# The down product of a quantized feed-forward turned to channels on partitions, with its scales applied out of PSUM

**Profiler page.** How to read it: one execution, slowest core, us unless ns; L and a number is a source line. 1 busy time by engine, 2 the same in 40 slices (tenths; PEclk the granted TensorE clock), 3 DMA queues, 4 the chain that set the end, 5 groups by cost and what they waited for, 6 DMA issues and landing times.

```text
span 1882.7 us, 22113 instructions
## 1 busy us (share of the span) xinstructions
PE 1793.6 (95%) x8060; PEld 1429.3 (76%) x8060; DVE 918.4 (49%) x1511; ACT 578.1 (31%) x1242; POOL 568.7 (30%) x721
## 2 busy tenths in 40 slices
PE   6773899999999999999999999999999999999997
PEld 2342788888887888888887888888888788888886
DVE  3666454453555555454645545464544535353511
ACT  3442414233241513333141423324142313131311
POOL 2242324233242323223232322324242323232323
PEclk9986899999999999999999999999999999999999
DMA  7422121221302222220311321031211111111110
GB/s 212 132 91 78 35 95 62 78 68 43 103 34 73 79 79 68 77 69 34 102 45 62 101 79 56 34 107 40 96 62 56 62 56 62 51 62 50 62 40 23
DMA packets 78669, 132.73 MB, mean 71 GB/s; under 512 B 15704, under 2 KB 16216, under 8 KB 78560
## 3 DMA queue, kind: packets, MB, share of 16 engines
q1 hardware_dynamic: 76832, 128.16, 20.9%
q10 hardware_dynamic: 1728, 3.15, 0.5%
HBM read 80.94 MB, written 50.34 MB: 70 GB/s over the span
## 4 chain that ended last, share of the span: by engine, by line
PE 89%; DVE 5%; ACT 2%; issue 1%; SPq 1%; POOL 1%; DMA 1%; POOLq 0%; DVEq 0%; ACTq 0%
PE gate_ps L1218 17%; PE up_ps L1218 17%; PE y_ps L1235 16%; PE up_ps L1223 8%; PE gate_ps L1223 8%; PE y_ps L1239 8%; PE bank L1167 5%; PE bank L1172 2%; PE bank L1158 2%; PE bank L1189 1%; PE bank L1196 1%; PE bank L1150 1%; DVE two L888 1%; PE gate_ps L1261 1%; DVE raw L1063 1%
## 5 line engine op out<-in xcount | busy, mean ns | idle before, releaser
L538 POOL TENSOR_TENSOR h<-silu_up,h 128x512 fp32r<-128x512 f32 x176 | 236.0, 1341 | 1055.9 <-PE y_ps L1239 1055.9
L1218 PE MATMUL gate_ps<-ffn_x,gu_w 128*128 128x512 f32 x1408 | 360.3, 398 | 2.8 <-ACT ffn_x L658 2.4
L1235 PE MATMUL y_ps<-dn_w,h 128*128 128x512 f32 x1408 | 361.3, 399 | 0.0
L1218 PE MATMUL up_ps<-ffn_x,gu_w 128*128 128x512 f32 x1408 | 351.1, 392 | 0.0
L1218 PEld LDWEIGHTS up_ps<-ffn_x,gu_w 128*128 128x128 f32 x1408 | 264.4, 188 | 57.6
L1218 PEld LDWEIGHTS gate_ps<-ffn_x,gu_w 128*128 128x128 f32 x1408 | 260.0, 189 | 57.7 <-issue 2.8
L1235 PEld LDWEIGHTS y_ps<-dn_w,h 128*128 128x128 f32 x1408 | 259.7, 189 | 52.1
L675 ACT ACTIVATE h<-silu_up 128x512 fp32r<-128x512 f32 x176 | 111.3, 633 | 537.6 <-DVE silu_up L962 537.6
L956 DVE SCALAR_TENSOR_TENSOR silu_up<-gate_ps,silu_up 128x512 f32<-128x512 f32 x176 | 121.0, 687 | 246.8 <-ACT silu_up L666 245.8
L666 ACT ACTIVATE silu_up<-gate_ps 128x512 f32<-128x512 f32 x176 | 105.4, 599 | 398.4 <-PE gate_ps L1223 397.4
L962 DVE SCALAR_TENSOR_TENSOR silu_up<-up_ps,silu_up 128x512 f32<-128x512 f32 x176 | 121.6, 691 | 165.1 <-PE up_ps L1223 162.0
(11 more groups left out here) (116 smaller groups left out, 1798.7 us busy)
## 6 DMA issues: line engine op xcount, KB each, us to landing
ug_scratch<-ugo SPq DMA_DIRECT2D x64, 256.0 KB, 3.2
chan<-ug_scratch SPq DMA_DIRECT2D x64, 256.0 KB, 4.3
xb<-in_L_attn_u_dram SPq DMA_DIRECT2D x64, 256.0 KB, 3.2
xnew_scratch<-xb SPq DMA_DIRECT2D x64, 256.0 KB, 2.9
rows<-in_L_attn_u_dram SPq DMA_DIRECT2D x52, 256.0 KB, 5.7
xb<-xnew_scratch SPq DMA_DIRECT2D x32, 256.0 KB, 2.6
two<-xnew_scratch SPq DMA_DIRECT2D x32, 256.0 KB, 2.7
out_dram<-xb SPq DMA_DIRECT2D x32, 256.0 KB, 2.0
```

Source lines behind the costliest of these rows:

```text
L538: nc.gpsimd.tensor_tensor(H2[:, :], S[:, i % 2, :], H1[:, i % 2, :].bitcast(F32), ALU.subtract).then_inc(S_["h2_ok"], 1)
L1218: nc.tensor.matmul(dst[:, :], w[:, k, col:col + P], X1[:, k, :], start=(k == 0 and w is W1), stop=False)
L1235: nc.tensor.matmul(yps[s][:, :], H1[:, i % 2, P * s:P * (s + 1)], v[:, i, :], start=(i == 0 and v is V1), stop=False)
```

**Old kernel.**

| | before |
|---|---|
| median of 3 runs (lowest to highest) | 1883.36 us (1882.82 to 1884.52) |
| the profiled execution: time, span | 1884.44 us, 1882.7 us |
| TensorE busy, products and transposes | 1793.6 us (95%), 8060 |
| VectorE, ScalarE, GpSimd busy | 918.4, 578.1, 568.7 us (49%, 31%, 30%) |
| chain of work that ended last, share of TensorE | 89% |
| TensorE busy from 300 to 500 us | 200.0 of 200 us, granted clock 1.00 |
| TensorE busy from 100 to 200 us (prologue) | 53.96 of 100 us, granted clock 0.73 |

**Reference program.**

```python
mod = (silu(c) @ wmod).reshape(4, 6, 1, 512)            # sa, ca, ga, sb, cb, gb for each batch
h = layernorm(x) * (1 + ca) + sa                        # x: 4 x 2048 x 512, float32
g = sigmoid(h @ gate_w.T + gate_b); u_g = h * g
s = running sum along time of b * u_g with decay tanh(a)
x = x + ga * (c * s + d_eff * u_g)                      # d_eff from the mean of u_g over time
h = layernorm(x) * (1 + cb) + sb
gate, up = h @ w_gu.T                                   # 512 -> 2 x 1408, 4-bit weights, a scale per 128 inputs
y = (silu(gate) * up) @ w_down.T                        # 1408 -> 512, 4-bit weights, a scale per 128 inputs and output
x = x + gb * (y / sqrt(mean(y * y) + 1e-6))
```

**Change tried.** The weights become the stationary operand of the down product and the activations the moving one, so that a result has output channels on partitions and 512 tokens along the free axis. The weights are kept without their scale, as exact values, in one copy; a chunk then takes 8 products (4 blocks of channels with H1, the same 4 with H2). The scale of a chunk and channel is applied when the four banks are read: chunk 0 by ScalarE, later chunks by VectorE (three banks, scaled and added to the sum in SBUF in one operation) and by ScalarE and GpSimd (the fourth). The finished sum is transposed back to rows by 16 transposes of 128 x 128 (out_T), in chunk 0 of the next tile, where the normalization and the output of a tile now follow as well. H2 gets a second buffer, the pieces of the other tiles move by a chunk or so, xT and hT2 are transposed by channel block, norm_rows of the attention half runs a tile earlier in chunk 9, and one multiplication of the scan moves from VectorE to ScalarE. The core of the diff, engines in the order GpSimd, ScalarE, VectorE, TensorE:

```diff
-        V1 = sb("dn_w1", [P, NCH, D], F32R)
-        V2 = sb("dn_w2", [P, NCH, D], F32R)
+        V = sb("dn_w", [P, NCH, D], F32R)
+        acc = sb("y_acc", [P, DC, TOK], F32)
+        part = sb("y_part", [P, 2, TOK], F32)
+        yo = sb("y_out", [P, NSUB, D], F32)
...
+            def add_part(n, i):
+
+                t = by_pool(n, i)
+                pool.wait_ge(S_["acc_a"], by_act(n, i, 3))
+                if i > 1:
+                    pool.wait_ge(S_["acc_p"], t - 1)
+                nc.gpsimd.tensor_tensor(acc[:, 3, :], part[:, t % 2, :], acc[:, 3, :],
+                                        ALU.add).then_inc(S_["acc_p"], 1)
...
+            def step(n, with_a, with_p, with_next):
                 for i in range(NCH):
+                    if i == 0 and n:
+                        add_part(n - 1, NCH - 2)
+                        add_part(n - 1, NCH - 1)
+                    if i >= 3:
+                        add_part(n, i - 2)
+                    if with_next and i == 9:
+                        rstd_a(n + TPB + 1, 0)
+                        rstd_a(n + TPB + 1, 1)
+                    if i == 1 and n:
+                        for s in range(NSUB):
+                            final(n - 1, s)
+                        for s in range(NSUB):
+                            add_out(n - 1, s)
                     chunk_h2(n, i)
...
+            def scan_mul(r, e):
+
+                act.wait_ge(S_["p_scan"], 4 * r + e + 1)
+                act.wait_ge(S_["coef_ok"], bt_of(r) + 1)
+                nc.scalar.activation(chan[:, e, :], chan[:, e, :], ACT.Copy,
+                                     scale=coef[:, 1, e:e + 1]).then_inc(S_["p_mul"], 1)
...
+            def evict(n, i):
+
+                q = NCH * n + i
                 if i == 0:
                     act.wait_ge(S_["y_mm"], START + 4 * n)
+                    for c_ in range(DC):
+                        act.wait_ge(S_["d_mm"], 4 * q + c_ + 1)
+                        nc.scalar.activation(acc[:, c_, :], yps[c_][:, :], ACT.Copy,
+                                             scale=dscale[:, c_, 0:1]).then_inc(S_["acc_a"], 1)
                 else:
+                    t = by_pool(n, i)
+                    act.wait_ge(S_["d_mm"], 4 * q + 4)
+                    if t >= 3:
+                        act.wait_ge(S_["acc_p"], t - 2)
+                    nc.scalar.activation(part[:, t % 2, :], yps[3][:, :], ACT.Copy,
+                                         scale=dscale[:, 3, i:i + 1]).then_inc(S_["acc_a"], 1)
...
             def step(n, j, with_a, with_p):
                 m, r = n + TPB, n + 1
                 for i in range(NCH):
-                    if with_a and j == 0 and i == 0:
-                        act.wait_ge(S_["gate_mm"], 4 * m)
-                        load_rows(m, (0, 1))
+                    if i == 0 and n:
+                        evict(n - 1, NCH - 2)
+                        evict(n - 1, NCH - 1)
+                    if i >= 2:
+                        evict(n, i - 2)
                     chunk_sig(n, i)
-                    if with_a and j == 0 and i == 1:
-                        act.wait_ge(S_["out_ok"], START + 4 * n)
-                        load_rows(m, (2, 3))
+                    if with_a and i == 1:
+                        x_block(m, 0, j, n)
+                        x_block(m, 1, j, n)
+                    if with_p and i == 5:
+                        scan_mul(r, 2)
                     chunk_h1(n, i)
-                    if with_a:
-                        if i in (1, 2):
-                            for s in (2 * i - 2, 2 * i - 1):
-                                x_evac(m, s, j, n)
-                        if i == 2:
-                            split_h(m)
-                        if i in (3, 4):
-                            for e in (2 * i - 6, 2 * i - 5):
-                                gate_sig(m, e)
+                    if i == 0 and n:
+                        final(n - 1)
+                    if with_a and i == 1:
+                        x_block(m, 2, j, n)
+                        x_block(m, 3, j, n)
+                        split_h(m)
+                    if with_a and i in (2, 3):
+                        for e in (2 * i - 4, 2 * i - 3):
+                            gate_sig(m, e)
                     if with_p:
-                        for s in {8: (0,), 9: (1,), 10: (2, 3)}.get(i, ()):
-                            h_evac(r, s, (j + 1) % TPB)
+                        for e in {4: (0, 1), 5: (3,)}.get(i, ()):
+                            scan_mul(r, e)
+                        if i == 9:
+                            for c_ in range(DC):
+                                h_evac(r, c_, (j + 1) % TPB)
                 if with_p:
                     for c_ in range(DC):
                         split_x(r, c_, True)
-                final(n)
...
+            def evict(n, i):
+
+                q = NCH * n + i
+                for c_ in range(3):
+                    dve.wait_ge(S_["d_mm"], 4 * q + c_ + 1)
+                    if i == 1:
+                        dve.wait_ge(S_["acc_a"], by_act(n, 0, c_))
+                    else:
+                        dve.wait_ge(S_["acc_v"], by_dve(n, i - 1, c_))
+                    nc.vector.scalar_tensor_tensor(out=acc[:, c_, :], in0=yps[c_][:, :], scalar=dscale[:, c_, i:i + 1],
+                                                   in1=acc[:, c_, :], op0=ALU.mult, op1=ALU.add
+                                                   ).then_inc(S_["acc_v"], 1)
...
+            def step(n, j, bt, with_a, with_p, with_next):
                 m, r = n + TPB, n + 1
                 for i in range(NCH):
-                    if i == 0 and j:
-                        rest = late(j - 1, with_a)
-                        chunk_h(n, i, between=lambda: final(n - 1, bt, j - 1, with_a, rest[:1]))
-                        final(n - 1, bt, j - 1, with_a, rest[1:])
-                    else:
-                        chunk_h(n, i)
-                    if with_a:
-                        if i in (0, 1):
-                            norm_rows(m, i)
-                        if i == 2:
-                            split_h(m)
-                        if i in (3, 4):
-                            for e in (2 * i - 6, 2 * i - 5):
-                                gated(m, e, j)
-                        if i == 4 and j == TPB - 1:
-                            u_total(bt + 1, m)
-                        if i == 5 and j == TPB - 1:
-                            new_coef(bt + 1)
+                    if i == 0 and n:
+                        evict(n - 1, NCH - 2)
+                        evict(n - 1, NCH - 1)
+                    if i >= 3:
+                        evict(n, i - 2)
+                    if i == 1 and n:
+                        final(n - 1, 0)
+                        final(n - 1, 1)
+                    chunk_gs(n, i)
+                    if i == 1 and n:
+                        final(n - 1, 2)
+                        final(n - 1, 3)
+                    if with_a and i == 2:
+                        split_h(m)
+                    if with_p and i == 5:
+                        scan(r, 2, (j + 1) % TPB)
+                        scan_tail(r, 1)
+                    if with_next and i == 9:
+                        norm_rows(m + 1, 0)
+                    chunk_h(n, i)
+                    if with_a and i in (2, 3):
+                        for e in (2 * i - 4, 2 * i - 3):
+                            gated(m, e, j)
+                    if with_a and i == 3 and j == TPB - 1:
+                        u_total(bt + 1, m)
+                    if with_a and i == 4 and j == TPB - 1:
+                        new_coef(bt + 1)
                     if with_p:
-                        turns = {5: (0,), 6: (1, 2, 3)} if j == TPB - 1 else {5: (0, 1), 6: (2, 3)}
-                        for e in turns.get(i, ()):
-                            scan(r, e, (j + 1) % TPB)
-                        if i == 7:
+                        if i == 4:
+                            scan(r, 0, (j + 1) % TPB)
+                            scan(r, 1, (j + 1) % TPB)
+                            scan_tail(r, 0)
+                        if i == 5:
+                            scan(r, 3, (j + 1) % TPB)
+                            scan_tail(r, 2)
+                            scan_tail(r, 3)
+                        if i == 6:
                             add_x(r, 0)
                             add_x(r, 1, after=0)
                             norm_p(r, 0, after=1)
-                        if i == 8:
+                        if i == 7:
                             add_x(r, 2)
                             norm_p(r, 1, after=2)
-                        if i == 9:
+                        if i == 8:
                             add_x(r, 3)
                             norm_p(r, 2, after=3)
                             norm_p(r, 3)
+                    if with_next and i == 9:
+                        norm_rows(m + 1, 1)
```

(119 more changed lines are left out.)

241 lines of the change are left out of this document (121 added, 120 removed).

**Forecast.** The prediction took TensorE to bound the kernel, but doubted it stays fed after the change: 1883 - 161 + 38 + 73 + 54 + 30 = 1917 us. It put the likeliest time at 1912 us, range 1845 to 1955.

**Outcome.** Slower: a run takes 4.2% more time than it did.

| | before | after |
|---|---|---|
| median (lowest to highest) | 1883.14 us (1882.82 to 1884.52), 4 runs | 1962.88 us (1961.03 to 1964.16), 4 runs |
| span of the profiled execution | 1882.7 us | 1959.3 us |
| first gate product of tile 0 | 196.2 us | 186.6 us |
| period of a tile with both halves | 107.2 us | 116.0 us |
| instructions of TensorE | 8060 | 7616 |

The changed kernel is slower: the ratio to the kernel before is 1.0421, 95% interval 1.0403 to 1.0439. The prologue ends 9.6 us earlier; nearly all that is lost is lost in the tiles (the tail is 4 us longer: from the start of the last four down products to the end of the span 16.1 us, before 12.0).

A forecast was written before the change was run, and what follows sets the result against it.

The forecast's parts named there:

- The saving: Down products on TensorE: 704 fewer (16 tiles, 11 chunks, 4 products) at 0.228 us each, 161 us less.
- Sixteen transposes a tile: TensorE, bringing the sum back to rows: 256 added transposes, four taking 0.60 us, together 38 us more.
- The wait at the tile's end behind split_x: Between products of chunks 9 and 10, chunk 9's eviction stands behind split_x: 4.9 us in 15 tiles, 73 us.
- The wait in chunk 9 behind norm_rows: ScalarE empties the first hT2 bank only after chunk_h1, which waits for norm_rows: 5 us in 11 tiles, 54 us.
- Crowding by the scans in chunks 4 to 6: Four scans of 1.8 us crowd VectorE's evictions: perhaps 2 us in 15 tiles, 30 us.
- the prologue with the tail: Start and end of the kernel: a lighter prologue and a longer tail, 5 us each, cancel.

**Why the prediction had the side right and the size wrong.**

The main cause of the measured outcome, 80 us more where 133 us less TensorE time was to be had, is the order in which VectorE and ScalarE take up the new evictions. They stand behind work that TensorE does not need yet, so TensorE waits twice in a tile, and after each wait it runs at half clock. With only two orders changed (on VectorE and ScalarE the eviction of chunk 9 ahead of split_x, which makes the next tile's inputs; on ScalarE two banks of hT2, the next tile's second layer norm, emptied ahead of chunk_h1, which makes the chunk's activations) the same operations took 1847.96 us instead of 1962.88 us: 115 of the 213 us, and 35 us faster than the kernel before. The other 98 us stay in part open (below).

Step by step:

- *The saving, 704 products of 0.228 us, 161 us*: right as a count of TensorE's work. *Sixteen transposes a tile, 38 us*: too much. The length of a group of four, 0.60 us, reaches past the start of the next product; from the first of the 16 transposes (1005.50 us) to the next instruction (1007.24 us) the trace of the changed kernel shows 1.74 us, 28 us over 16 tiles.
- *The wait at the tile's end behind split_x, 4.9 us in 15 tiles, 73 us*: right in its mechanism and nearly in its size. The trace shows 5.16 us a tile; TensorE's waits for VectorE's evictions came to 80.2 us in all. Putting that eviction first, alone, returned 101 us (1861.82 us).
- *The wait in chunk 9 behind norm_rows (another tile's layer norm on VectorE), 54 us*: right, 50.9 us. Taken away alone it returned only 26 us (1936.93 us), because the wait for VectorE's evictions rose from 80.2 to 113.7 us.
- *Crowding by the scans in chunks 4 to 6, 30 us*: right in its mechanism, somewhat too much. Transposes wait 0.4 to 1.2 us a tile for the scan, 7.8 us in all, and the eight products of chunk 5 take 2.72 us instead of 1.82, since VectorE comes late to the eviction of chunk 4: 14 us in 15 tiles, 22 us together.
- *What failed: products behind a wait were priced at full speed.* The prediction had no term for the clock. In one tile of the trace, TensorE idled 4.5 and 5.2 us and came out of both waits at a granted clock of 0.50, the 1.2 GHz level, for about the next 5 and 6 us; over the tiles the mean was 0.95, where it had been 1.00. Keeping TensorE busy with idle products through the waits held the mean at 1.00 and took 42 us off (1920.70 us). Those 42 us would have put the forecast of 1912 us at 1954 us. The Trainium skill's page "TensorE: Matmul & The Clock Gate", section "HAM oscillation — how this bites in real kernels", describes the same for waits on transfers: the wait between batches of products sends the clock back to half, and every batch then starts slow. The traces here agree for waits on VectorE and ScalarE, with 0.50 behind the waits and a mean of 1.00 when they are filled.
- *A second term was put at nothing*: behind the wait at the tile's end VectorE hands the banks over one at a time, about 0.7 us apart. The eight products of chunk 10 took 3.95 us from the first to the next gate product, against 1.82 us where the banks are free. With the clock held up by idle products they took 2.72 us; so 1.2 us of the excess are the clock, counted above, and 0.9 us the hand-over, 14 us in 15 tiles.

Added up: 1883 - 161 + 28 + 80 + 51 + 22 + 42 + 14, with 10 less for the prologue and 4 more for the tail (the forecast had put these at 5 each, cancelling), is 1953 us; 10 us of the 1963 us have no name. The transposes, the scans, the wait in chunk 9 and the prologue with the tail were together put some 27 us too high and hid part of the 63 us that the forecast left out, 42 of them the clock. That the miss was no larger than 51 us is luck.

What stays open: with both orders changed the kernel took 1848 us, where TensorE fed without a gap would need about 1883 - 161 + 28 = 1750 us. The trace with both orders changed shows where most of the 98 us are: in 11 tiles TensorE waits 2.9 us ahead of the products of chunk 9, 32 us, and in chunks 5, 9 and 10 eight products take 2.72, 3.38 and 3.05 us instead of 1.82, which is 3.7 us in a tile and by estimate some 40 us in those 11; part of it is again the half clock. Thinning out norm_rows (over 64 of 512 channels) returned 23 us, with the wait down to 1.3 us. The trace of that run shows VectorE busy without a gap from the eviction of chunk 8 to that of chunk 10, which would make the engine itself the limit there; no run took that chain apart, so this is not shown.

**What to carry to other kernels.**

When products are cut by reading PSUM every round, first write down, for each bank, what the evicting engine has to finish before the eviction, and put the eviction ahead of all work that TensorE does not wait for: here that order alone was worth 115 us. A wait of TensorE costs more than its length, since the clock may be at half behind it; price the products that follow it too, and test the share by filling the wait with idle products. Two waits that hang on the same busy engine do not return their sum: here the second, 51 us in all, returned 26 us alone and 14 us once the first was gone.

**What the runs showed of the hardware.**

The granted clock fell to 0.50 in idle times of TensorE of 4.5 and 5.2 us. With both orders changed, a wait of 2.9 us with thin work behind it was also followed by a low clock, here between 935.8 and 941.2 us (windows of that kernel):

```profile
932.80:935.70 2.90, 0.06 (x1) 0.00 (x0) 2.21 (x3) 0.00 (x0) 1.80 (x3) 1.00 0.00 0
935.80:941.20 5.40, 5.15 (x12) 2.96 (x13) 5.02 (x8) 2.48 (x5) 2.12 (x2) 0.68 0.02 3
```

With norm_rows thinned out the wait was 1.3 us, and the mean clock over the tiles was 1.00; yet in one tile it was 0.50 from 500 to 503 us. With the waits filled, the clock fell behind the remaining wait of about 1 us and the hand-over of the banks in two tiles of 15, and not in the others. So here a wait of about 1 us, with thin work behind it, cost the half clock in some tiles and not in others. And 498 products that nobody reads made a kernel 42 us faster, which no view of busy time would suggest: TensorE was busy for 1799.2 us instead of 1737.0 and done sooner.
